# Bias eviction of the Q and K projections on another engine, and the next block's cast and transposes at another window

**Profile.** How to read it: one execution, slowest core, us unless ns; L and a number is a source line. 1 busy time by engine, 2 the same in 40 slices (tenths; PEclk the granted TensorE clock), 3 DMA queues, 4 the chain that set the end, 5 groups by cost and what they waited for, 6 DMA issues and landing times.

```text
span 2504.3 us, 37449 instructions; the slowest of 8 cores (2475.0 to 2504.3 us)
## 1 busy us (share of the span) xinstructions
PE 1797.2 (72%) x12924; PEld 903.3 (36%) x12924; DVE 612.5 (24%) x1646; ACT 1031.4 (41%) x1637; POOL 420.1 (17%) x297
## 2 busy tenths in 40 slices
PE   0117787777868787786878687786978778687875
PEld 0103433333434333343443333343433334344332
DVE  1110303122140313223131412214031322313032
ACT  2202434343443534444443435344353444444343
POOL 0010212112021312103031211202031210302112
PEclk9978697888889798887979888887979888797987
DMA  6521010102011110202011010201111020201000
GB/s 186 152 49 37 23 46 24 62 18 68 10 34 43 35 51 20 66 9 66 11 38 47 24 62 18 68 9 40 38 36 50 20 65 9 76 2 38 13 18 34
DMA packets 111295, 107.61 MB, mean 43 GB/s; under 512 B 89602, under 2 KB 89602, under 8 KB 111108
## 3 DMA queue, kind: packets, MB, share of 16 engines
q1 hardware_dynamic: 101892, 71.66, 10.3%
q0 software_dynamic: 9216, 33.56, 3.4%
HBM read 54.81 MB, written 33.55 MB: 35 GB/s over the span
## 4 chain that ended last, share of the span: by engine, by line
PE 45%; SPq 26%; ACT 9%; DMA 7%; DVE 5%; issue 4%; POOL 4%; ACTq 0%; DVEq 0%; POOLq 0%
SPq L605 25%; PE p L646 19%; PE p L667 9%; PE p L394 6%; PE p L488 6%; ACT ep L730 4%; DMA xfm<-xb 2%; DVE y L454 2%; ACT aofm L544 2%; ACT outb L581 2%; PE ps L426 1%; PE u L810 1%; POOL y L441 1%; POOL y L499 1%; PE u L766 1%
## 5 line engine op out<-in xcount | busy, mean ns | idle before, releaser
L544 ACT ACTIVATE aofm<-y 128x1024 bf16<-128x1024 f32 x128 | 135.3, 1057 | 575.5 <-DVE y L454 425.3
L646 PE MATMUL p<-xfm,wq 128*128 128x512 bf16 x1024 | 249.8, 410 | 154.6 <-DMA xfm<-xb 154.6
L526 POOL DMA_DIRECT2D out<-outb x64 | 36.8, 575 | 1781.9 <-DVE x2fm L414 1652.5
L488 PE MATMUL p<-wt,x2fm 128*128 128x512 bf16 x1024 | 332.2, 498 | 0.0
L730 ACT ACTIVATE ep<-ps 128x512 bf16<-128x512 f32 x496 | 296.2, 597 | 83.3 <-PE ps L709 8.4
L709 PE MATMUL ps<-qfm,kfm 64*128 64x128 bf16 x1792 | 172.2, 253 | 220.3 <-ACT ep L730 216.6
L394 PE MATMUL p<-wo,aofm 128*128 128x512 bf16 x1024 | 309.8, 470 | 0.0
L432 DVE CAST xr<-ps 32x128 bf16<-32x128 f32 x64 | 17.9, 279 | 1008.4 <-PE ps L426 1008.4
L646 PE MATMUL p<-xfm,wk 128*128 128x512 bf16 x1024 | 223.6, 379 | 0.0
L667 PE MATMUL p<-wv,xfm 128*128 128x512 bf16 x1024 | 223.6, 379 | 0.0
L646 PEld LDWEIGHTS p<-xfm,wq 128*128 128x128 bf16 x1024 | 105.2, 104 | 294.4 <-issue 192.7
(11 more groups left out here) (81 smaller groups left out, 1708.5 us busy)
## 6 DMA issues: line engine op xcount, KB each, us to landing
x_sb<-x SPq DMA_DIRECT2D x16, 2048.0 KB, 8.5
out<-outb POOLq DMA_DIRECT2D x64, 512.0 KB, 3.0
xfm<-xb SPq DMA_TRANSPOSE x512, 2.3
y<-Wq SPq DMA_DIRECT2D x8, 512.0 KB, 4.0
y<-Wk SPq DMA_DIRECT2D x8, 512.0 KB, 4.3
y<-Wv SPq DMA_DIRECT2D x8, 512.0 KB, 4.6
y<-Wo SPq DMA_DIRECT2D x8, 512.0 KB, 4.2
y<-Wf SPq DMA_DIRECT2D x8, 512.0 KB, 4.5
```

What stands on the lines that cost most here:

```text
L488: fns = [(lambda e, ci=ci, b=bank, h=half, pw=pw: e.matmul(b[:], x2fm[:, pw, ci, :], wt[:, ci, h * 512:(h + 1) * 512], start=False, stop=( ...
L544: tok = kb.emit("ac", lambda e: e.activation(aofm[:].rearrange("p c f -> p (c f)"), ybuf[:], AF.Square, accum_out=cols[:, C_VAR:C_VAR + 1] ...
L646: fns = [(lambda e, ci=ci, b=bank, co=co, wm=wmat: e.matmul(b[:], wm[:, ci, co * 128:(co + 1) * 128], xfm[:, ci, :], start=(ci == 0), stop ...
```

**Old kernel.**

| what | value |
|---|---|
| time, median of 3 runs | 2501.9 us (2498.08 to 2507.7) |
| the profiled execution's own time | 2505.98 us |
| span of its slowest core | 2504.3 us (the others from 2475.0) |
| TensorE matmuls busy | 1797.2 us (72%) |
| ScalarE busy | 1031.4 us (41%) |
| VectorE busy | 612.5 us (24%) |
| GpSimd busy | 420.1 us (17%) |
| share of the chain that ended last: TensorE, SyncE's queue | 45%, 26% |

**Computes.**

```python
q = x @ Wq + bq
k = x @ Wk + bk
v = x @ Wv + bv
out = _local_attn(split(q), split(k), split(v))   # 16 heads of 64, windows of 128, one window back
out = out.transpose(0, 2, 1, 3).reshape(b, n, dim) @ Wo + bo
x = _layernorm(x + out, axis=-1)
base = einsum('bsd,od->bso', x, W) + b
correction = einsum('bsr,or->bso', einsum('bsd,dr->bsr', x, V_r), C)
x = _layernorm(x + base + correction, axis=-1)
```

**Change tried.** The eviction that adds the bias to Q and K goes from ScalarE (an activation) to VectorE (a tensor_scalar addition). The cast and the transposes of the next block are issued in the pass of window 1, right after the load, rather than in that of window 2. The evictions of V stay on ScalarE.

```diff
@@ -652,11 +652,13 @@
                         bres.did_wr(tok)
-                        tok = kb.emit("ac", lambda e, b=bank, co=co, d=dst, bi=bias:
-                                      e.activation(d[:, co, :], b[:], AF.Identity,
-                                                   bias=bi[:, co:co + 1]),
+                        tok = kb.emit("ve", lambda e, b=bank, co=co, d=dst, bi=bias:
+                                      e.tensor_scalar(
+                                          out=d[:, co, :], in0=b[:],
+                                          scalar1=bi[:, co:co + 1], scalar2=None,
+                                          op0=ALU.add),
                                       waits=bres.rd()
-                                      + (dres.wr() if co == 0 else []), inc="ac")
+                                      + (dres.wr() if co == 0 else []), inc="ve")
                         bres.did_rd(tok)
@@ -685,7 +687,6 @@
             if att and wt_ == 1 and st + 1 < NST:
                 load_x(st + 1)
-            if att and wt_ == 2 and st + 1 < NST:
                 cast_xb(st + 1)
```

**Effect.** Run time went down by 3.8%.

The changed kernel takes 2408.26 us (median of 10 runs; before: 2503.77 us, also of 10). The ratio is 0.9622, 95% interval 0.9605 to 0.9639, so it is 3.8% faster. The forecast of 2390 us had the direction right, its range of 2360 to 2425 us holds the measured time, and it put the gain at 112 us where 95.5 us were measured. Some executions on these chips are disturbed and last longer, whatever the kernel: the two medians here count them, and the ratios and the times given for the experiments leave them out.

What follows compares the result with a forecast made beforehand. It took TensorE's wait for the transposes at each block's start as the limit, with the chain of waits running through TensorE there afterwards. Sum: 2501.9 - 113 + 21 - 20 = 2390 us, range 2360 to 2425.

Steps and rivals of the forecast that it cites:

- The wait for the transposes goes entirely: Before each block's Q, K and V projections: TensorE's 7.5 us wait disappears in 15 blocks after the first, saving 113 us.
- VectorE keeps up with the banks: Q and K evictions: VectorE takes 0.69 us, a bank comes every 1.73 us; only the block's start waits, 21 us in all.
- The clock that the wait cost at the block's start: After each block-start wait: 1.8 us per block lost to slower clock, mostly regained; 27 us at most, 20 us counted.
- The strongest way to the other side: Cast or transposes gain nothing, and queued VectorE evictions cost each block 4 us: 2562 us; chance of slower 0.02.

**Why the prediction was right, and where its sum was off.**

The main cause of the gain is the earlier cast. Before, TensorE stood at each block's start until the last of 32 DMA transposes had landed: 117.6 us in the 15 blocks after the first, on the core that was the slowest. With the cast one window earlier that wait is zero in every one of them. Moving the cast and transposes alone, with Q and K still evicted on ScalarE, took 2378.6 us (ratio 0.9448, 0.9385 to 0.9510); moving the evictions alone changed nothing (0.9986, 0.9929 to 1.0042).

Point by point:

- *The wait for the transposes goes entirely, 113 us.* Right, the mechanism too: 117.6 us on that core. The transposes took 41.7 us of the 45.5 us that they had before; now the last one is issued 19 us before the block begins.
- *VectorE keeps up with the banks, apart from the block's start, where it is busy with copies: 1.4 us per block, 21 us.* The mechanism was right, and the size 1.8 us, 27.0 us in all. The forecast took 0.69 us for the eviction from another instruction that reads a bank of the same size; the tensor_scalar took 0.75 us. The rest is the gaps between one engine's end and the next one's start, 0.15 to 0.18 us each in the timeline, which the sum left out.
- *The clock that the wait cost at the block's start (0.54 in the four microseconds after it) comes back, 20 us net.* This is the term that was mis-sized. The Q matmuls did fall by 21.8 us, from 249.8 to 228.0 us on that core. But the forecast treated the rest of the block as unchanged, and the five other groups of matmuls whose time moved grew by 15.3 us together, so the term brought 6.5 us and not 20. The difference lies in the windows, where TensorE keeps stopping for ScalarE's exponentials: after the change every block from the second on has a window at 0.69 or 0.70 that lasts about 26 us, where before, from the third block on, the windows beside the projections ran at 0.78 to 0.83 and lasted 24.2 us at most.
- Together: 117.6 - 27.0 + (21.8 - 15.3) = 97.1 us from these terms, where that core's span fell by 100.1 us, 95.5 us were measured between the medians, and 112 us had been forecast. The total stayed in the range because the largest term was right; the errors of the two others, 6 and 13.5 us, went the same way.
- *The strongest way to the other side, the evictions on VectorE costing each block 4 us.* It did not turn the result, but a smaller cost of the evictions is real. On one chip, the full change took 2405.0 us and the cast moved alone 2378.6 us, so adding the evictions to the cast costs 26.4 us, 1.8 us per block. The forecast had it as one of several terms and not as a part that the change would be better without.

That cost arises at the block's start. With only the first two of the sixteen evictions put back on ScalarE the kernel took 2379 to 2381 us, as fast as with all sixteen there, although VectorE still did fourteen. The wait itself grew by only about 7 us (27.0 against 20.1 us in all). In the traces the difference shows as block lengths: a block lasts either about 133.2 or about 136.5 us, and in the longer one a window lasts 25.0 to 26.6 us at a granted clock of 0.69 to 0.73; of the shorter ones only the block that opens the second sequence, with a little less work, has such a window. With the full change all 14 blocks that were compared are long, with the cast alone only 7 of 14 on the slowest core, and 7 x 3.3 = 23 us. These lengths do not follow the wait: a long block lasts about 136.5 us whether it opens with a wait of 1.8 us, of 1.3 us or of none. Giving VectorE's copies to ScalarE removed the wait of 27 us altogether and yet gained only about 14 us, with 11 of 14 blocks still at 136.5 us; at 2388 to 2392 us that kernel, though measured on another chip, is slower than the two that still wait 1.3 to 1.4 us per block. A wait removed ahead of windows whose clock is unsteady was not paid out in full.

Such a stretch's granted clock is a mean of two levels. Through a block's projections it is 1.00, the full 2.4 GHz; just before and at the opening of the same block's long window it is 0.50, the 1.2 GHz level, after TensorE had stood 4.35 us for ScalarE's exponentials. The rows are of after: one of TensorE's timeline, then stretches with the columns length, PE, PEld, DVE, ACT, POOL busy, clock, DMA share, GB/s.

```profile
1202.22 0.58 PE L710 MATMUL ps<-qfm,kfm 64*128 64x128 bf16 x4 [4.35 <-ACT ep L731]
```

```profile
1140.00:1178.00 38.00, 37.89 (x176) 17.14 (x176) 11.26 (x15) 4.10 (x7) 6.19 (x4) 1.00 0.21 70
1202.00:1204.00 2.00, 1.46 (x12) 1.01 (x12) 0.00 (x0) 1.56 (x4) 1.98 (x2) 0.50 0.50 203
1205.20:1207.00 1.80, 1.80 (x11) 1.05 (x12) 0.28 (x1) 1.50 (x3) 1.74 (x1) 0.50 0.00 0
```

The Trainium skill's page "TensorE: Matmul & The Clock Gate" (Part 1, "What's actually happening") says that the gate has these two states and sets them by how busy TensorE has been recently; the trace agrees, the clock falling in the windows, where TensorE stops for ScalarE's exponentials, and not in the projections. Why no block of the full change, whose wait is 0.4 us longer, gets the shorter form is not shown; no run varied the block's start while keeping its waits the same.

**What to carry to other kernels.**

When a prefetch ends late by less than one stage, issuing it one stage earlier can win the whole wait, as here, if the buffer that it fills is free by then; read both from the trace. A change made of two parts should be tried in parts: here the half that looked neutral, work moved to a less busy engine, took back a fifth of the gain. Its first piece stood behind two copies on that engine at the block's start, and with the first two of sixteen pieces put back the cost was gone: look at what the engine does at the moment when the buffer is needed, and not only at its busy share. Where TensorE's clock moves between its levels within a repeated block, count the gain from block lengths in the trace, and not from the sum of waits.

**What was unexpected of the hardware.**

- With the cast at window 1, blocks of nearly equal work come in two lengths, about 133.2 and 136.5 us, with nothing between 133.7 and 136.1 from the second block on, and which block gets which is nearly fixed: the cast moved alone gave the same order of long and short blocks on all eight cores of one chip and on six of another, but for the last block. The full change gave 14 long blocks on every core of both its traces.
- An eviction of one 128x512 f32 bank with a bias per partition took 687 ns on ScalarE and 751 ns on VectorE, while VectorE's tensor_tensor on the same shape took 691 ns.
- The wait for the transposes differed by core before: 117.9 us on core 1, of which 36.1 in the first block, and 154.6 us on core 4. With it went most of the difference between the cores, 29 us before and 6 us after.
